# Mean and variance of four tiles: seven elementwise operations in place of four aggregates and an add

## What was changed

For four tiles or fewer, `variances` had a way of its own: one `bn_aggr` for each tile and one add of epsilon. The change takes this way out, so that all calls go by the other one, which treats all tiles of the call in each of its seven or eight operations. In `stats` the four `bn_aggr` and the add are replaced by seven operations of the same kind. The tiles for mean and variance, which were interleaved in `moments`, become tiles of their own.

```diff
@@ def variances(nc, dve, own, done, G, bs, eps, twice, link=None):
     st, both, apart, spread = (G.st[:, bs], *(G.spread[:, n, bs] for n in range(3)))
     link = link or Link(dve, own)
-    tiles = range(NB)[bs]
-    if len(tiles) <= QUAD:
-        for b in tiles:
-            link.note(nc.vector.bn_aggr(G.moments[:, b, :], G.st[:, b, :, :].rearrange("p a c -> p (a c)")))
-        link.catch()
-        nc.vector.tensor_scalar(G.rs[:, bs], G.var[:, bs], eps, None, ALU.add).then_inc(done, 1)
-        return
     link.note(nc.vector.tensor_tensor(apart, st[:, :, 0, 1], st[:, :, 1, 1], ALU.subtract))
     link.note(nc.vector.tensor_tensor(both, st[:, :, 0, 1], st[:, :, 1, 1], ALU.add))
     link(nc.vector.tensor_tensor(spread, st[:, :, 0, 2], st[:, :, 1, 2], ALU.add))
@@ in l2_ffn_and_l3
         st = s.sb("st", [P, QUAD, 2, 3])
-        small = s.sb("small", [P, 2, QUAD])
-        ve, rs = (small[:, n, :] for n in range(2))
-        out_moments = s.sb("out_moments", [P, QUAD, 2])
-        mean = out_moments[:, :, 0]
+        small = s.sb("small", [P, 6, QUAD])
+        both, apart, spread, mean, ve, rs = (small[:, n, :] for n in range(6))
@@ stats(q)
                 link.catch()
-                for j in range(QUAD):
-                    link.note(nc.vector.bn_aggr(out_moments[:, j, :], st[:, j, :, :].rearrange("p a c -> p (a c)")))
-                link.catch()
-                nc.vector.tensor_scalar(ve, out_moments[:, :, 1], 1e-6, None, ALU.add).then_inc(var_ready, 1)
+                link.note(nc.vector.tensor_tensor(both, st[:, :, 0, 1], st[:, :, 1, 1], ALU.add))
+                link.note(nc.vector.tensor_tensor(apart, st[:, :, 0, 1], st[:, :, 1, 1], ALU.subtract))
+                link(nc.vector.tensor_tensor(spread, st[:, :, 0, 2], st[:, :, 1, 2], ALU.add))
+
+                link(nc.vector.tensor_tensor(apart, apart, apart, ALU.mult))
+                link(nc.vector.scalar_tensor_tensor(apart, apart, D / 4, spread, ALU.mult, ALU.add))
+                link(nc.vector.tensor_scalar(mean, both, 0.5, None, ALU.mult))
+                nc.vector.tensor_scalar(ve, apart, 1.0 / D, 1e-6, ALU.mult, ALU.add).then_inc(var_ready, 1)
@@ in program
-        G.rs, G.rs2, G.neg_half = (sb(name, [P, NB]) for name in ("rs", "rs2", "neg_half"))
-        G.moments = sb("moments", [P, NB, 2])
-        G.mean, G.var = G.moments[:, :, 0], G.moments[:, :, 1]
+        G.mean, G.rs, G.rs2, G.var, G.neg_half = (sb(name, [P, NB]) for name in ("mean", "rs", "rs2", "var", "neg_half"))
```

## What the kernel has to compute

```python
def _layernorm(x, axis=-1, eps=1e-05):
    m = jnp.mean(x, axis=axis, keepdims=True)
    v = jnp.var(x, axis=axis, keepdims=True)
    return (x - m) / jnp.sqrt(v + eps)
...
    x = x + _L3_attn_ref(_layernorm(x, axis=-1), ...)
    x = x + _L3_xattn_ref(_layernorm(x, axis=-1), ctx_1024, ctx_1024, L3_xattn_w, L3_xattn_u)
    x = x + _L3_ffn_ref(_layernorm(x, axis=-1), ...)
    return x
```

```python
        out = (q * states + aug).reshape(b, s, h * d)
        out = out @ Wo + bo
        mean = jnp.mean(out, axis=-1, keepdims=True)
        var = jnp.var(out, axis=-1, keepdims=True)
        return (out - mean) * jax.lax.rsqrt(var + LN_EPS) * ln_scale + ln_bias
```

## Baseline

| | us |
|---|---|
| median of three runs (lowest, highest) | 1525.42 (1523.37, 1526.69) |
| the profiled execution, its own time | 1526.69 |
| its span in the profile | 1524.8 |
| TensorE matmul, busy | 1337.0 (88%) |
| VectorE, busy | 1158.2 (76%) |
| ScalarE, busy | 893.6 (59%) |
| GpSimd, busy | 771.8 (51%) |
| TensorE's granted clock, mean, as a share of full speed | 0.951 |

### Its profile

How to read it: one execution, slowest core, us unless ns; L and a number is a source line. 1 busy time by engine, 2 the same in 40 slices (tenths; PEclk the granted TensorE clock), 3 DMA queues, 4 the chain that set the end, 5 groups by cost and what they waited for, 6 DMA issues and landing times. The chain is left out here.

```text
span 1524.8 us, 28305 instructions
## 1 busy us (share of the span) xinstructions
PE 1337.0 (88%) x9632; PEld 881.1 (58%) x9632; DVE 1158.2 (76%) x2479; ACT 893.6 (59%) x2756; POOL 771.8 (51%) x736
## 2 busy tenths in 40 slices
PE   6997978899799999898999987899998688877894
PEld 4565545455577775463333433788887434437794
DVE  6998667699587775465899999777775778887664
ACT  4885523487677772215777774677675254444763
POOL 5667552223664541414998898333335222554554
PEclk9999989999999999998999999999999699977997
DMA  8000000000000000002000000000000400001353
GB/s 319 2 2 2 2 1 1 1 1 2 1 2 2 1 2 0 1 1 99 1 1 1 0 1 1 1 2 2 2 2 2 145 0 1 1 1 56 110 165 100
DMA packets 38493, 39.47 MB, mean 26 GB/s; under 512 B 2128, under 2 KB 35536, under 8 KB 37584
## 3 DMA queue, kind: packets, MB, share of 16 engines
q1 hardware_dynamic: 36304, 33.48, 6.6%
q0 software_dynamic: 2048, 4.20, 0.9%
HBM read 23.52 MB, written 14.16 MB: 25 GB/s over the span
## 5 line engine op out<-in xcount | busy, mean ns | idle before, releaser
L844 POOL TENSOR_TENSOR l_xattn_probs<-l_xattn_probs,l_xattn_recip 128x512 f32<-128x512 f32 x128 | 133.1, 1040 | 221.4 <-DVE l_xattn_recip L783 221.0
L1067 ACT ACTIVATE l_attn_probs<-ps,l_attn_neg_max 128x128 f32<-128x128 f32 x512 | 151.2, 390 | 36.7 <-DVE l_attn_neg_max L1140 36.7
L2812 POOL TENSOR_TENSOR l_mamba_hc<-l_mamba_h,l_mamba_c 128x512 f32<-128x512 f32 x128 | 160.4, 1281 | 0.0
L2734 DVE TENSOR_TENSOR_SCAN l_mamba_h<-ps,l_mamba_dBx 128x512 f32<-128x512 f32 x128 | 152.3, 1210 | 1.0
L2505 PE MATMUL ps<-l_mamba_hc,w_const 128*128 128x512 f32 x256 | 136.9, 621 | 16.6 <-POOL l_mamba_hc L2812 16.0
L778 DVE COPY l_xattn_probsT<-ps 128x512 f32<-128x512 f32 x128 | 87.9, 687 | 72.3 <-PE ps L630 72.3
L729 ACT ACTIVATE l_xattn_probs<-ps,l_xattn_neg_max 128x128 f32<-128x128 f32 x256 | 91.7, 389 | 41.6 <-DVE l_xattn_neg_max L773 41.6
L253 POOL TENSOR_TENSOR rs<-rs,neg_half 128x4 f32<-128x4 f32 (+1 forms) x32 | 43.3, 1353 | 141.3 <-DVE rs L236 77.8
L2631 ACT ACTIVATE ps<-l_mamba_th,l_mamba_w_a_bias,l_mamba_w_a_scale 128x508 f32<-128x508 f32 x128 | 97.7, 781 | 18.3 <-DVE l_mamba_h L2734 17.6
L729 ACT ACTIVATE l_xattn_probs<-l_xattn_biased,l_xattn_neg_max 128x128 f32<-128x128 f32 x256 | 99.4, 391 | 12.2 <-DVE l_xattn_neg_max L773 12.2
L630 PE MATMUL ps<-w_const,l_xattn_probs 128*128 128x128 f32 x512 | 81.7, 283 | 10.1 <-DVE l_xattn_probsT L778 5.3
(11 more groups left out here) (593 smaller groups left out, 3634.6 us busy)
## 6 DMA issues: line engine op xcount, KB each, us to landing
sorted_in<-l_nothing SPq DMA_DIRECT2D x4, 1344.0 KB, 11.6
sorted_out<-l_wide SPq DMA_DIRECT2D x8, 512.0 KB, 3.6
w_early<-in_l_moe SPq DMA_DIRECT2D x1, 3688.0 KB, 11.2
l_large<-sorted_in SPq DMA_DIRECT2D x4, 576.0 KB
w_l_xattn<-in_l_xattn SPq DMA_DIRECT2D x1, 2176.0 KB, 18.5
l_large<-sorted_in SPq DMA_DIRECT2D x4, 512.0 KB
w_early<-in_l_xattn SPq DMA_DIRECT2D x1, 1890.0 KB, 11.5
sorted_out<-l_wide SPq DMA_DIRECT2D x4, 320.0 KB, 2.6
```

Source lines behind the costliest of these rows:

```text
L844: nc.gpsimd.tensor_tensor(probs[:, D % 2, n, :, :], probs[:, D % 2, n, :, :], along(recip[:, D % 2, n, :], [P, HALF, P]), ALU.mult).then_i ...
L1067: ins = nc.scalar.activation(probs[:, t % 4, g, :], S_of(t)[:, g * P:(g + 1) * P], ACT.Exp, bias=neg_max[:, t % 2, g:g + 1], accum_out=total)
L2734: nc.vector.tensor_tensor_scan(flat(h[:, t % 2, half, :, :]), G.ps[:, DA_BANK[half], :], flat(dBx[:, t % 2, half, :, :]), 0.0, ALU.mult, A ...
L2812: nc.gpsimd.tensor_tensor(heads4(hc[:, t % 4, half, :]), h[:, t % 2, half, :, :], c_sb[:, t % 3, :, :], ALU.mult).then_inc((hc0_set, hc1_s ...
```

## Measured

The kernel now needs 0.61% more time.

| | before | changed |
|---|---|---|
| median, us (lowest, highest) | 1526.69 (1523.37, 1528.75), 5 runs | 1534.82 (1532.93, 1540.68), 5 runs |
| ratio to before | | 1.0061, 95% interval 1.0045 to 1.0078 |
| the profiled execution, its own time, us | 1526.69 | 1544.78 |
| its span, us | 1524.8 | 1543.0 |
| VectorE busy, us (operations) | 1158.2 (2479) | 1173.0 (2536) |

The change costs 8.1 us. The profiled execution of the changed kernel took 10 us more than the median of its timed runs; so its span is not compared with that of before as a whole, but stretch by stretch.

What follows compares the result with a forecast made beforehand. It took VectorE as the path for most of the last 375 us; 1.4 + 0.5 + 4 = 5.9 us of delays, less 0.4 us for absorbing waits, gave 1531.0 us, range 1527.0 to 1535.5 us.

Steps and rivals of the forecast that it cites:

- the statistics get 0.48 us longer a group, by the form with twelve tiles: Each of 24 groups: variance ready after 1.06 us, as the twelve-tile form takes, instead of 0.58 us; 0.48 us longer.
- such small operations have a fixed cost: Seven dependent operations of 0.17 to 0.18 us on twelve tiles, set by fixed time; the same taken for four tiles.
- For the four groups of the attention's output the forecast took 0.6 us: Attention's output, mean computed ahead of the variance on a waited step: about 0.6 us longer per group, an estimate.
- little is lost at the starts of sublayers and in the second sublayer, 1.9 us: Sublayer starts: seven places at some 0.2 us, 1.4 us; second sublayer's groups, TensorE having work of its own: 0.5 us.
- the 0.2 us assumed: Sublayer starts: some 0.2 us left at each of seven places, since GpSimd normalizes its own tile beside the aggregates.
- the chain passes through VectorE's groups eight times in layer 3, 4 us: Last 375 us, VectorE the path most of the time: chain of waits passes the aggregates eight times, 0.5 us each, 4 us.
- the sum: Whole kernel: 1.4 + 0.5 + 4 = 5.9 us of delays on the path, predicting 1531.0 us.
- the delay acts through the later variance and GpSimd's power: Change placed between four statistics and GpSimd's power; at sublayer starts the power began 0.19 us after the variance was ready.
- took 0.4 off: Deduction of 0.4 us from the 5.9 us, for waits that absorb a late start.

## Looking back

### Why the direction was right and the size too small

**Main cause.** Seven elementwise operations hold VectorE 0.4 us longer than four aggregates and an add (0.89 us against 0.49 us up to VectorE's next operation). In layer 3 VectorE is often what the rest waits for, so a part of the added time lengthens the kernel directly. And the longer pauses of TensorE behind it go with a fall of the granted clock to half just ahead of dense fp32 matmuls, which cost some 6 us in one piece in both profiles of the changed kernel. With both, the change took 8.1 us in the first set of runs (1534.82 against 1526.69 us) and 11.3 us in the second (1538.31 against 1527.03 us). What VectorE's time costs by itself lies between about 5 and 7 us. The change outside layer 3 alone cost 1.5 us, and that in layer 3 alone 3.3 us in its runs at a high clock, together 4.8 us. With TensorE's pauses filled with short matmuls the changed kernel was 6.5 us slower than the equally filled kernel before (1533.58 against 1527.05 us), and the thirteen of thirty unfilled runs of the changed kernel with a mean clock of 0.952 or more were 6.9 us slower than the kernel before (1533.83 against 1526.97 us). The rest goes with the clock: the fifteen runs at 0.950 or less took 1539.02 us in the middle, 5.2 us more than those thirteen.

**That the statistics get 0.48 us longer a group, by the form with twelve tiles: right in kind, a little too large.** With four tiles it is 0.41 us (0.99 against 0.58 us to the ready variance). The forecast said that such small operations have a fixed cost, and the rows bear it out: 0.15 to 0.17 us with 4 columns, 0.17 to 0.18 us with 12. The Trainium skill, "VectorE: DVE Perf Modes", section "The TRN2 errata", says the same in general, that an operation on SBUF pays a fixed extra latency per instruction, not a factor; these traces agree in so far as a third of the columns saved 0.01 to 0.02 us. It is why four tiles in one operation save nothing over twelve, and why seven operations, three of them behind a wait, lose against four short aggregates issued back to back. For the four groups of the attention's output the forecast took 0.6 us, by estimate; in the one that was read, the variance came 0.53 us later (1.12 us against 0.59 us).

**That little is lost at the starts of sublayers and in the second sublayer, 1.9 us: right.** With the change outside layer 3 alone the kernel took 1.5 us more (ratio 1.0010, interval 1.0000 to 1.0020). At one joint the power began 0.30 us later, not the 0.2 us assumed, 0.11 us of the 0.41 hidden behind GpSimd's tile; but the later start does not show up at every joint in full: in a second profile of the changed kernel the first marked round of layer 3 began just 0.30 us later than before (1241.15 against 1240.85 us). Single profiles scatter by more than that: without the change up to this round it began at 1238.88 to 1240.85 us in four profiles, with it at 1240.44 to 1245.87 us in four.

**That the chain passes through VectorE's groups eight times in layer 3, 4 us: about right for the direct cost.** The chain of the changed kernel, too, passes through eight groups. With the change in layer 3 alone five of eight runs took 1528.5 to 1531.0 us, with 1530.33 us in the middle, 3.3 us over the 1527.03 us before. The other three took 1537.2 to 1538.4 us, and that lot the sum had no term for.

**That the delay acts through the later variance and GpSimd's power, as the forecast took it for the starts of sublayers: not needed in layer 3.** With the aggregates left alone and five spare operations behind each group of layer 3, so that the variance was as early as before, the kernel took 1539.11 us, a ratio of 1.0073, no less than the change itself. In the changed kernel's chain of waits the group at 1260 us is followed by VectorE's next multiplication, not by the power (a later one, at 1447 us, is followed by the power). So VectorE's time alone is enough for the loss; what the late variance adds was not measured by itself.

**The step that failed: the sum had no term for TensorE's clock.** It added up 5.9 us of delays and took 0.4 off, which gave 1531.0 us, 5.6 us or 0.37% over 1525.42 us, where the interval of the measured ratio is 0.45 to 0.78%. That sum is close to what VectorE's time costs by itself, 5 to 7 us. But the forecast treated TensorE as only waiting for VectorE, each group 0.5 us late giving 0.5 us at most, and put the clock at nothing. In both profiles of the changed kernel the round of layer 3 that begins at 1245.87 and 1241.15 us took 46.91 us, where the same round took 40.30 us before (from 1240.85 us). Of these 6.6 us one group explains 0.4 us. The rest goes with the half clock, which lasted 13.6 us (1266.5 to 1280.1 us) and 13.7 us: from 1260 to 1280 us the mean granted clock was 0.66 in place of 1.00, and pairs of fp32 matmuls took 2.07 us in place of 1.02 to 1.12 us. With the pauses filled the clock stayed at 1.00 and the round took 40.69 us, 0.41 us over the filled kernel before; with the next round the change cost 2.0 us filled and 8.9 us unfilled. The profile of the kernel before had the hint: TensorE's clock row goes between 6 and 9 tenths over the slices of layer 3, so the clock fell in this stage already without the change, and a delay of VectorE there can cost more than its length. The range, 1527.0 to 1535.5 us, had little room for it: the median of the first set, 1534.82 us, lies just inside, that of the second, 1538.31 us, outside, and 17 of all 30 runs lie above it.

The Trainium skill, "TensorE: Matmul & The Clock Gate", section "What's actually happening", puts the gate down to how busy TensorE has been recently, and says that the point of transition moves between runs. The traces fit both without proving either: the pause of 2.17 us that preceded the fall was 1.87 us before, the fall came 1.0 us after the end of this pause in the changed kernel and 0.3 us after it with the change in layer 3 alone, and one and the same kernel, with the change in layer 3 alone, gave runs of 1528.5 to 1531.0 us at a mean clock of 0.954 to 0.955 and runs of 1537.2 to 1538.4 us at 0.949 to 0.951.

**What stays open.** Whether the longer pause or its shifted place lets the clock fall: TensorE was busy for 13.34 us between 1240 and 1260 us in the kernel before and 13.51 us in the changed kernel's second profile, and only the second lost its clock behind it. VectorE's share is known only to between 5 and 7 us: the filled pair still differs in its mean clocks (0.952 to 0.956 against 0.954 to 0.960), and the two halves of the change, 1.5 and 3.8 us by their medians, give 5.3 us, less than the 8.1 or 11.3 us of the whole. Both profiles of the changed kernel are of runs with a low clock, so whether its quicker runs lost the 6 us in this round is not known. The split between single groups of layer 3 was not measured either. The times alone separate filled from unfilled changed kernels only barely (ratios 1.0046, interval 1.0032 to 1.0061, and 1.0078, interval 1.0056 to 1.0101).

### What to carry to other kernels

For statistics of a few tiles, count instructions and dependent waits, not elements: four short aggregates issued back to back held VectorE 0.49 us, seven elementwise operations with waits between them 0.89 us. Where VectorE feeds TensorE and the profile shows a granted clock below full, price a delay of VectorE with a further term: one round of 40 us that loses the clock ahead of dense matmuls costs 6 us here, fifteen times the delay of one group. To see what a slower kernel owes to the clock, compare runs of like mean clock, and fill TensorE's pauses with short matmuls in both kernels and compare these two; with six runs of a kernel whose times spread over 6 us and more, the times alone hardly settle it.

### What was not expected of the hardware

A delay of 0.4 us on VectorE came out as a round of 46.91 us in place of 40.30 us, with a granted clock that fell 1.0 us after a pause of 2.17 us and stayed at half for 13.6 us, through the matmuls behind it. With the change in layer 3 alone the same pause came with a fall 0.3 us after it, the clock was at half for 3.4 us (1258.8 to 1262.2 us), and the round took 42.06 us. The fall came at the same matmuls in two profiles of the changed kernel, and the round was equally long to the hundredth of a microsecond, although one of them ran 4.7 us later than the other at that point.
